# Row stage of a graph kernel: seven of 392 gathers of x issued row by row by the sync engine

**Profiler page.** The page is one execution under the profiler, slowest core; times in us unless marked ns, Lnnn a source line. Parts: engine busy times, 40 slices in busy tenths (PEclk is TensorE's granted clock), DMA queues, the critical chain, the costliest instruction groups (busy, mean ns, idle before and its releaser), DMA issues.

```text
span 1450.7 us, 24442 instructions
## 1 busy us (share of the span) xinstructions
PE 1056.1 (73%) x6191; PEld 805.8 (56%) x6191; DVE 1157.9 (80%) x3818; ACT 773.5 (53%) x2040; POOL 1096.3 (76%) x985
## 2 busy tenths in 40 slices
PE   4877778787777755555554696776788888888864
PEld 3666556665555645555554464444566666665653
DVE  7999999999899999888888685656776777777752
ACT  3998988889898956665555232222222222222211
POOL 6777777777777717777777778787888888888885
PEclk9899999999999967787677599889999999999988
DMA  5787777778787645555554333333333333333332
GB/s 153 230 261 241 241 241 242 240 244 253 231 256 240 212 157 165 179 179 174 171 176 146 99 52 54 53 51 52 53 54 51 53 55 55 53 54 54 50 41 27
DMA packets 181796, 202.74 MB, mean 140 GB/s; under 512 B 24777, under 2 KB 134225, under 8 KB 181657
## 3 DMA queue, kind: packets, MB, share of 16 engines
q1 hardware_dynamic: 123711, 129.49, 28.0%
q0 software_dynamic: 56272, 71.16, 24.8%
q10 hardware_dynamic: 1674, 0.53, 0.2%
HBM read 90.62 MB, written 109.66 MB: 138 GB/s over the span
## 4 chain that ended last, share of the span: by engine, by line
POOL 49%; issue 17%; PE 15%; DVE 9%; DMA 7%; ACT 1%; ACTq 1%; SPq 0%; POOLq 0%; DVEq 0%
POOL out_dram L1266 12%; POOL out_dram L1172 12%; POOL XE L1252 6%; PE bank L1535 5%; POOL XN L178 5%; POOL XE L178 5%; POOL R L178 5%; POOL O L178 5%; DMA XE<-out_dram,gidx 3%; PE bank L1510 2%; PE bank L1506 2%; DVE st L539 2%; PE bank L1504 1%; DVE BD L577 1%; PE bank L1497 1%
## 5 line engine op out<-in xcount | busy, mean ns | idle before, releaser
L1172 POOL DMA_INDIRECT out_dram<-BD,BS x196 | 205.5, 1048 | 93.2 <-issue 58.8
L1252 POOL DMA_INDIRECT XE<-out_dram,gidx x189 | 188.3, 996 | 60.4 <-issue 51.5
L1119 PE MATMUL bank<-BD 128*128 128x128 f32 x392 | 109.0, 373 | 119.7 <-DVE BD L997 119.7
L775 ACT ACTIVATE BD<-BD,nmr,rstd 128x128 f32<-128x128 f32 x392 | 171.8, 490 | 40.8 <-DVE nmr L560 39.0
L1266 POOL DMA_INDIRECT out_dram<-BS,sx x100 | 159.2, 1592 | 36.1 <-issue 32.2
L1331 DVE TENSOR_SCALAR H<-bank,key 128x512 f32<-128x512 f32 x132 | 98.6, 747 | 102.7 <-PE bank L1473 102.7
L1266 POOL DMA_INDIRECT out_dram<-TS,sx x96 | 152.7, 1590 | 34.5 <-issue 28.7
L849 PE MATMUL bank<-wes,TS 128*128 128x132 f32 x392 | 100.6, 340 | 82.2 <-ACT TS L786 81.0
L1119 PEld LDWEIGHTS bank<-BD 128*128 128x128 f32 x392 | 86.1, 271 | 130.0 <-issue 130.0
L1535 PEld LDWEIGHTS bank<-XN,H 128*128 128x128 f32 x1056 | 124.6, 194 | 16.2 <-issue 14.8
L836 PE MATMUL bank<-ident,BD 128*128 128x128 f32 x588 | 108.8, 293 | 32.4 <-DVE BD L553 21.9
(11 more groups left out here) (237 smaller groups left out, 2976.2 us busy)
## 6 DMA issues: line engine op xcount, KB each, us to landing
out_dram<-BD SPq DMA_DIRECT2D x96, 512.0 KB, 2.9
BD<-out_dram SPq DMA_DIRECT2D x896, 0.5 KB
base_rows<-BD SPq DMA_DIRECT2D x49, 256.0 KB, 4.3
BD<-base_rows SPq DMA_DIRECT2D x49, 256.0 KB, 3.4
H<-BD SPq DMA_DIRECT2D x49, 256.0 KB, 2.8
XN<-in_x_dram SPq DMA_DIRECT2D x13, 512.0 KB
BD<-bond_rows SPq DMA_DIRECT2D x49, 128.0 KB, 2.2
bond_rows<-in_edge_attr_dram SPq DMA_DIRECT2D x50, 125.0 KB
```

Source lines behind the costliest of these rows:

```text
L775: last = nc.scalar.activation(OT[u][:, g, w:w + D], OT[u][:, g, w + D:w + 2 * D], ACT.Relu, bias=nmr[:, slot, t:t + 1], scale=rstd[:, slot ...
L1119: nc.tensor.matmul(ps[6][:, 0:D], DG[u][:, c, :], BS4[u][:, c, :], start=first, stop=final, skip_group_check=True)
L1172: pool.indirect_dma_start(out, bass.IndirectOffsetOnAxis(sidx[:, it * G4 + c:it * G4 + c + 1], 0), RO4[u][:, c, :], None, bounds_check=lim ...
L1252: pool.indirect_dma_start(XS4[u][:, c, :], None, halves, bass.IndirectOffsetOnAxis(gidx[:, j, 0:1], 0), bounds_check=None, oob_is_err=Fals ...
```

**Starting point.**

| what | value |
|---|---|
| time, median of 3 runs | 1459.3 us (1458.95 to 1461.91) |
| profiled execution, its own time | 1452.38 us |
| span of the profile | 1450.7 us |
| row stage | about 0 to 515 us |
| VectorE busy over the span | 1157.9 us (80%) |
| GpSimd busy over the span | 1096.3 us (76%) |
| TensorE busy over the span | 1056.1 us (73%) |
| ScalarE busy over the span | 773.5 us (53%) |
| L178, the 392 gathers of the row stage | 0.975 to 1.001 us each, by buffer |

**Computes.**

```python
h = jnp.maximum(_layernorm(x, axis=-1), 0.0)
# layer 0, with h as x
h = (x @ W_embed).reshape(n, H, D)
dot_src = jnp.einsum('nhd,hd->nh', h, a_src)
dot_dst = jnp.einsum('nhd,hd->nh', h, a_dst)
z = dot_src[src] + dot_dst[dst]
...
msg = h[src] * prob[:, :, None]
out = jax.ops.segment_sum(msg, dst, num_segments=n)
out = out.reshape(n, H * D) + x @ W_lin + bias[None, :]
# layer 1
messages = jnp.concatenate([h[row], h[col], bond_emb], axis=-1)
messages = jax.nn.relu(messages @ W1 + b1) @ W2 + b2
h_new = jax.ops.segment_sum(messages * bond_weights, row, num_segments=h.shape[0])
```

**Change tried.** The source gather of column 3 is left out of GpSimd's list in turns 12, 18, ..., 48. In the six turns before, the sync engine loads 128 byte offsets, 32 registers at a time, and issues one 512-byte transfer per row into one of two side buffers that lie in the last two columns of the feature table H. Four turns ahead of use it moves the buffer into its place by one transfer. VectorE computes the offsets once, at turn 0, and waits for the move ahead of its statistics.

```diff
@@ -17,6 +17,7 @@
 F32 = mybir.dt.float32
 BF16 = mybir.dt.bfloat16
 I32 = mybir.dt.int32
+U8 = mybir.dt.uint8
 ALU = mybir.AluOpType
 ACT = mybir.ActivationFunctionType
 AX_X = mybir.AxisListType.X
@@ -167,6 +168,21 @@
         ld_xe = [[sem(f"l0_gathered{u}{c}") for c in range(G4)] for u in range(4)]
         N0, N1, DST, SRC = range(4)
 
+        TAKEN = range(12, STOP - 1, 6)
+        PERIOD = TAKEN.step
+        ROWB = 4 * D
+        NTAKEN = len(TAKEN)
+        ocol = sb("ocol", [P, NTAKEN], I32)
+        orow = H[0:1, 178 * HW:178 * HW + NTAKEN * P].bitcast(I32)
+        XR = [H[:, (COLS - 2 + n) * HW:(COLS - 2 + n) * HW + D] for n in range(2)]
+        xflat = x.bitcast(U8).rearrange("n c -> (n c)").rearrange("(o c) -> o c", o=1)
+        ld_orow, offs_ready = sem("l0_row_indices"), sem("l0_offsets")
+        ld_row = [sem(f"l0_rows{n}") for n in range(2)]
+        delivered = sem("l0_rows_delivered")
+
+        def row_by_row(it, c, s):
+            return it in TAKEN and c == G4 - 1 and s == 0
+
         def edge(it, g):
             return G4 * (it - AHEAD) + g
 
@@ -175,6 +191,8 @@
                 if it >= AHEAD + 4:
                     pool.wait_ge(out_taken, G4 * (it - 4) + c + 1)
                 for s in range(2):
+                    if row_by_row(it, c, s):
+                        continue
                     pool.indirect_dma_start(XA[it % 4][:, c, SRC - s, :], None, x,
                                             bass.IndirectOffsetOnAxis(gidx[:, edge(it, c), s:s + 1], 0),
                                             bounds_check=None, oob_is_err=False).then_inc(landed[c], 16)
@@ -469,6 +487,9 @@
         def edge_turns(it):
             return it // 4 + (it % 4 >= AHEAD)
 
+        def gathered_rows(it, g):
+            return 16 * sum(not row_by_row(n, g, s) for n in range(AHEAD, it + 1) if n % 4 == it % 4 for s in range(2))
+
         def rows_stored(eng, *slots):
             for u in slots:
                 for half in range(2):
@@ -492,10 +513,41 @@
                     sp.dma_start(rows[lo:hi, 2 * half:2 * half + 2, :], OT[u][lo:hi, 2 * half:2 * half + 2, 0:4 * D]
                                  ).then_inc(st_o[u][half], 16)
 
+            regs = []
+
+            def offsets():
+                sp.wait_ge(offs_ready, 1)
+                with nc.allow_non_contiguous_dma(reason="one offset per partition"):
+                    for k in range(NTAKEN):
+                        sp.dma_start(orow[:, k * P:(k + 1) * P], ocol[:, k:k + 1]).then_inc(ld_orow, 16)
+
+            def fetch_rows(it, half):
+                for k, n in enumerate(TAKEN):
+                    turn = it - (n - 4 - PERIOD)
+                    if not 0 <= turn < PERIOD:
+                        continue
+                    if k == 0 and turn == 0 and half == 0:
+                        sp.wait_ge(ld_orow, 16 * NTAKEN)
+                    if k >= 2 and turn == 0 and half == 0:
+                        sp.wait_ge(delivered, 16 * (k - 1))
+                    cuts = [P * (3 * turn + m) // (3 * PERIOD) for m in (0, 2, 3)]
+                    for r in range(cuts[half], cuts[half + 1]):
+                        if r % 32 == 0:
+                            regs[:] = [sp.alloc_register(f"taken{k}_{r + m}") for m in range(32)]
+                            sp.load(regs, orow[:, k * P + r:k * P + r + 32])
+                        at = sp.snap(regs[r % 32], donate=True, min_val=0, max_val=(N - 1) * ROWB)
+                        sp.dma_start(XR[k % 2][r:r + 1, :].bitcast(U8), xflat[:, bass.ds(at, ROWB)]).then_inc(ld_row[k % 2], 16)
+
+            def deliver(n):
+                k = TAKEN.index(n)
+                sp.wait_ge(ld_row[k % 2], 16 * P * (k // 2 + 1))
+                sp.dma_start(XA[n % 4][:, G4 - 1, SRC, :], XR[k % 2]).then_inc(delivered, 16)
+
             for it in range(STOP):
                 u = it % 4
                 if nodes(it - 3):
                     store(it - 3, 1)
+                fetch_rows(it, 0)
                 if nodes(it - 2):
                     store(it - 2, 0)
                 if edges(it) or nodes(it + 4):
@@ -505,11 +557,16 @@
                                  OT[u][:, :, 5 * D:6 * D]).then_inc(st_b[u], 16)
                 if nodes(it + 4):
                     load_nodes(sp, it + 4)
+                if it + 4 in TAKEN:
+                    deliver(it + 4)
+                if it == 0:
+                    offsets()
                 if it < PIECES:
                     n = E // PIECES
                     sp.dma_start(bonds2[bass.ds(flag * (P * COLS) + it * n, n), :].rearrange("e c -> (e c)").rearrange("(a m) -> a m", a=P),
                                  bond[it * n:(it + 1) * n, :].rearrange("e c -> (e c)").rearrange("(a m) -> a m", a=P)
                                  ).then_inc(bond_rows, 16)
+                fetch_rows(it, 1)
             for u in range(4):
                 sp.wait_ge(st_b[u], 16 * (ITS // 4 + (u == (STOP - 1) % 4)))
             for half in range(2):
@@ -534,7 +591,9 @@
                     if pair == 0:
                         dve.wait_ge(ld_xn[u], 16 * (it // 4 + 1))
                     if pair % 2:
-                        dve.wait_ge(ld_xe[u][g], 32 * edge_turns(it))
+                        dve.wait_ge(ld_xe[u][g], gathered_rows(it, g))
+                        if row_by_row(it, g, 0):
+                            dve.wait_ge(delivered, 16 * (TAKEN.index(it) + 1))
                     q = 2 * (pair % 2)
                     last = nc.vector.bn_stats(st[:, u, pair, :], XA[u][:, g, q:q + 2, :].rearrange("p q d -> p d q"))
                 return last
@@ -659,6 +718,9 @@
                     link(scaled_logits(0, MOST))
                 take(it, 0)
                 if it == 0:
+                    first = edge(TAKEN[0], G4 - 1)
+                    nc.vector.tensor_scalar(ocol[:, :], gidx[:, first::G4 * PERIOD, 0][:, 0:NTAKEN], float(ROWB), None,
+                                            ALU.mult).then_inc(offs_ready, 1)
                     edge_ends()
                 if it == 1:
                     logit_weights()
```

**Effect.** Change in run time: +6.7%.

The changed kernel takes 1556.2 us (median of 8 runs, 1553.6 to 1558.7) against 1459.1 us before: a ratio of 1.0666, 95% interval 1.0654 to 1.0678, or 97 us slower. The span grew from 1450.7 to 1553.5 us. The last sum that VectorE takes in the row stage starts at 629.5 us where it started at 528.7 us, so 101 of the 103 us lie in this stage.

A forecast was written before the change was run, and what follows sets the result against it. The prediction took GpSimd's gathers to bound the row stage: 1459.3 us, minus 9 for seven gathers removed, plus 3 for VectorE waiting on later node loads, gave 1453 us, range 1449 to 1500.

The forecast's parts named there:

- GpSimd bound the stage, and seven gathers were worth up to 9 us: Row stage: gathers set the pace by some 0.9 us a turn; removing seven at 1.29 us saves at most 9 us.
- the sum to make, and the slack in it: Sync engine, row stage: 3.3 us of own work in a 10.3 us turn, plus 21 fetched rows a turn.
- the slow case: Row stage: at 0.38 us a row the sync engine sets an 11.4 us turn, about 1505 us; chance of slower 0.37.
- the price of a row: Sync engine, row stage: fetching one row was estimated at 0.31 to 0.38 us, 6.6 to 8.1 us a turn.
- The lower end: Sync engine, row stage: 0.31 us a row, a 9.9 us turn, just fitting into the 10.1 us left.
- the likeliest case: Row stage: the sync engine just fits its turn and the gain shrinks by about 3 us, giving 1453 us.
- just fits: Row stage: the sync engine's turn, 9.9 us at the lowest price, stays within the 10.1 us turn left.
- late node loads would make VectorE wait: Row stage: node loads issued some 5 us later make VectorE wait now and then, costing about 3 us.

**Why the prediction was wrong.**

The prediction was 1453 us, in a range of 1449 to 1500; measured were 1556.2 us.

**The main cause is the issue time of the sync engine.** It had 273 us of waits in 400 us before and has 2.8 us after, while a turn of the row stage went from 10.3 to 12.7 us. Over the 42 turns in which rows are fetched, 2.4 us each make 101 us. With every row transfer kept but the registers loaded once, the kernel took 1493.0 us; with as many transfers at fixed addresses and no registers, 1470.7 us; with three gathers replaced and so half as many rows a turn, 1455.3 us, faster than before. The Trainium skill has this case on its page Perfetto Trace Analysis, section Optimizing DMA Performance: a kernel can be bound by the sequencer that issues the transfers, whose track is then solid. The trace agrees that the sequencer is the limit, with 2.8 us of waits in 400, but 55 of these 400 us are register loads and not the issuing of transfers.

**Right: GpSimd bound the stage, and seven gathers were worth up to 9 us.** With the gathers left out and nothing in their place the kernel took 1451.3 us, 7.8 us less.

**Right: the sum to make, and the slack in it.** The sync engine had 3.3 us of work in a turn of 10.3 us, and 21.3 rows a turn went on top. The prediction named this engine as the danger and put the slow case at 1505 us, which lies outside its own range, and still 51 us under what was measured.

**Wrong: the price of a row.** This is the step that failed. A row was put at 0.31 to 0.38 us of the sync engine, on the ground that no multiply is needed and 32 registers are loaded at once, and it cost 0.43 us. The term came out as follows.

| term of one row | put at | measured |
|---|---|---|
| transfer, move and gaps | not separated | 0.34 us on average, 0.32 us in the median (228 + 29 ns and two gaps of some 35 ns) |
| share of a register load | not separated | 0.08 us (2.70 us with its gap, for 32) |
| together | 0.31 to 0.38 us | 0.43 us (0.342 + 0.084) |
| rest of the sync engine's turn | 3.3 us | 3.6 us, one move in six turns included |
| sync engine's turn | 9.9 to 11.4 us | 9.1 + 3.6 = 12.7 us, for 21.3 rows |

The lower end, on which the likeliest case stood, was less than the bare transfer without any load. Dropping the multiply did save: seven gathers of the last stage are fetched the same way, but with 16 registers to a load and a multiply for each row, and a row there stands at 0.42 us without its load, from six rows in 2.35 us. Loading 32 registers at once saved next to nothing: 16 took 1.23 us in the last stage, which is 0.08 us a register, and 32 took 2.60 us on average here, 0.08 us a register as well. Among rows 32 took 2.13 us, 0.07 us a register, but half of the loads stood directly behind an output store and took 3.0 us. The Trainium skill, page DMA: Bandwidth & Descriptors, section Latency and other measured facts, gives such a load a floor of about 600 ns. The loads here lay at 1.9 to 3.1 us, so the number of registers weighs more than the floor. The sum at hand was one number in the trace: 21 rows in 10.23 us, or 13.5 us a turn. Taken as it stood it gave about 1590 us, the multiply included, nearer to the measured 1556 us than the point forecast was.

**Wrong: "just fits" as the likeliest case.** At the upper end of the forecast's own price the turn was 11.4 us, against the 10.1 us at which GpSimd would have kept the pace; only the lowest seventh of that range fitted. Even rows at fixed addresses, 0.33 us each and with no load at all, gave 1470.7 us. The middle of the forecast's price range should have carried the point, and that was a loss.

**Half right: late node loads would make VectorE wait.** VectorE did wait 80 us in 400 for node loads, where the forecast had put the effect at 3 us, but doing away with these waits gave nothing back: with all rows of a turn moved behind the node load VectorE waited for none, and the kernel took 1581.7 us, 25 us more. The sync engine was nearly full in either order (10.8 us of waits in 400), and what makes the extra 25 us is not shown. ScalarE's waits for stores, 105 us in 400, were not foreseen at all.

**What to carry to other kernels.**

Before work is moved to an idle queue, write its turn as a sum: own work, plus instructions times the interval between them in a trace of the same form, register loads among them, and compare it with the turn to be kept. Below the turn it costs nothing (three gathers moved: 1455.3 against 1459.1 us), above it every microsecond counts in every turn (seven moved: 1556.2 us). An engine that waits 68% of the time is not free for 128 small transfers of 0.43 us in place of one gather of 1.3 us: the same rows cost 55 us of the one and 1.3 us of the other. Averages belong in such a sum, as medians hide the slow ones (0.34 against 0.32 us a row), and so does the place in the queue: a load behind a store cost 3.0 us and one among rows 2.1 us.

**What the runs showed of the hardware that was not expected.**

- A load of registers from on-chip memory is not a fixed cost that larger loads spread out: 16 registers took 1.15 to 1.40 us in the last stage, and 32 took 2.12 to 2.15 us among rows in the row stage.
- The same load took 2.92 to 3.12 us directly behind an output store, in 13 of 13 cases, and 2.91 to 3.50 us in 11 of 11 in the kernel with three gathers replaced. The cause is open.
- A transfer of one row at a fixed address took longer to issue than one whose address stands in a register, 252 against 228 ns. As the move of the register goes, a row still took a little less from start to start: 0.29 against 0.32 us in the median, and 22 us of the whole time against the kernel with one register load (1470.7 and 1493.0 us).
- The time to issue the same large transfer depends on what stands around it. The node load (of one buffer set) took 0.97 us with rows ahead of it and 1.32 us with all rows behind it, the spill 0.46 and 0.87 us. The cause is open.
- TensorE's granted clock between 100 and 500 us fell from 0.97 to 0.84 of full speed, means between its levels of 2.4 and 1.2 GHz, and its busy time from 312 to 297 us. It was idle for 103 of the 400 us in place of 88, with waits of up to 3.5 us in place of 2.2. In the changed kernel this did not set the pace, as TensorE has some 4% of the stage's chain.
